# A macaron layer on eight cores: unread TensorE products in its serial stretches, score-first global attention, and reordered engine programs

**Trace summary.** One profiled execution on the slowest core, in us unless ns is written; L12 is line 12 of the kernel. 1 busy time (PEld: TensorE's weight loads), 2 busy tenths in 40 slices (PEclk: granted clock), 3 DMA queues, 4 the chain that ended last, 5 costly groups with the idle time before them and its releaser, 6 DMA issues. The chain is left out here.

```text
span 906.6 us, 36834 instructions; the slowest of 8 cores (894.6 to 906.6 us)
## 1 busy us (share of the span) xinstructions
PE 800.1 (88%) x14802; PEld 573.4 (63%) x14802; DVE 679.4 (75%) x1238; ACT 652.1 (72%) x1342; POOL 667.6 (74%) x1031
## 2 busy tenths in 40 slices
PE   5699999999999989999878957998899889899885
PEld 2377777777777767667653234666666666666664
DVE  5788898899889989989642065887788788788752
ACT  4588788788788788788746725767787678777762
POOL 4988889888878989988411047888888788788740
PEclk9878888888888999999988958999999999999996
DMA  8744244425435436232107001234325343252110
GB/s 249 213 137 130 72 127 125 127 64 149 130 87 154 122 87 172 78 80 60 50 1 234 1 1 48 72 88 120 103 72 148 85 123 97 72 148 67 48 50 9
DMA packets 56058, 90.70 MB, mean 100 GB/s; under 512 B 10064, under 2 KB 17232, under 8 KB 55888
## 3 DMA queue, kind: packets, MB, share of 16 engines
q1 hardware_dynamic: 55888, 88.34, 35.4%
HBM read 34.63 MB, written 9.63 MB: 49 GB/s over the span
## 5 line engine op out<-in xcount | busy, mean ns | idle before, releaser
L1259 POOL TENSOR_TENSOR rot<-t 128x512 f32<-128x512 f32 x168 | 213.6, 1273 | 52.4 <-DVE t L1062 50.2
L1298 POOL TENSOR_TENSOR qkn<-rot,rn 128x512 f32<-128x512 f32 x168 | 173.2, 1042 | 3.8 <-POOL rn L1280 0.2
L840 ACT ACTIVATE sq<-duo 128x512 f32<-128x512 f32 x168 | 100.8, 601 | 61.5 <-PE duo L549 59.9
L1061 DVE TENSOR_TENSOR t<-duo,table 128x512 f32<-128x512 f32 x168 | 115.0, 685 | 33.5 <-ACT sq L840 24.9
L581 PE MATMUL duo<-ident,qkn 128*128 128x128 f32 x672 | 107.5, 291 | 12.2 <-POOL qkn L1298 9.7
L547 PE MATMUL duo<-w_pair,in_hi 128*128 128x512 f16 x252 | 104.0, 413 | 14.7 <-DVE t L1062 8.4
L1062 DVE TENSOR_TENSOR t<-duo,table 128x512 f32<-128x512 f32 x168 | 114.1, 679 | 0.0
L581 PEld LDWEIGHTS duo<-ident,qkn 128*128 128x128 f32 x672 | 81.0, 150 | 39.1 <-issue 19.3
L548 PE MATMUL duo<-w_pair,in_hi 128*128 128x512 f16 x252 | 103.8, 412 | 1.3 <-issue 1.3
L549 PE MATMUL duo<-w_pair,in_lo 128*128 128x512 f16 x252 | 103.7, 412 | 0.0
L1068 DVE TENSOR_REDUCE n<-sq 128x16 f32<-128x1024 f32 x84 | 101.8, 1212 | 1.7 <-ACT sq L840 1.0
(11 more groups left out here) (158 smaller groups left out, 1648.3 us busy)
## 6 DMA issues: line engine op xcount, KB each, us to landing
arena<-arena SPq DMA_DIRECT2D x252, 128.0 KB
arena<-arena SPq DMA_DIRECT2D x168, 64.0 KB
w_stage<-in_wqkv SPq DMA_DIRECT2D x36, 256.0 KB, 5.2
w_split<-w_pair SPq DMA_DIRECT2D x36, 256.0 KB, 3.8
w_pair<-w_split SPq DMA_DIRECT2D x36, 256.0 KB, 3.7
lw<-in_layer_w SPq DMA_DIRECT2D x24, 256.0 KB, 4.0
lw<-in_layer_w SPq DMA_DIRECT2D x24, 170.5 KB, 4.5
lw<-in_layer_w SPq DMA_DIRECT2D x12, 192.0 KB, 5.3
```

The source lines that it names most:

```text
L1061: dve.tensor_tensor(t1[:, b, :].rearrange("p (h d) -> p h d", d=DH), src, cos, ALU.mult)
L1259: pool.tensor_tensor(rot[:, c, :], t1[:, c % 2, :], t2[:, c % 2, :], ALU.add).then_inc(pool_add, 1)
L1298: pool.tensor_tensor(qkn[:, c, :].rearrange("p (h d) -> p h d", d=DH), rot[:, c, :].rearrange("p (h d) -> p h d", d=DH), rn[:, c, :].unsqu ...
```

**Old kernel.**

| | before |
|---|---|
| time, median of 3 runs (range) | 903.06 us (901.75 to 904.25) |
| the profiled execution: its time; span of its slowest core | 908.36 us; 906.6 us |
| spans of the 8 cores | 894.6 to 906.6 us |
| PE busy, share of the span | 800.1 us, 88% |
| DVE, ACT, POOL busy | 679.4, 652.1, 667.6 us |
| clock granted to TensorE, mean of the core, lowest and highest core | 0.909 and 0.961 |
| first product of a projection in the stacks (L547, 128x512 f16), x252 | 104.0 us, 413 ns each |
| POOL rotary add (L1259), x168 | 213.6 us, 1273 ns each |

**Reference program.**

```python
def _L0_ffn_ref(x, ...):                      # HIDDEN 128, 6 layers, 16 heads of 64, window 32
    for i in range(DEPTH):
        x = attn_layer(shift_tokens(x), Wqkv[i], q_scale[i], k_scale[i], Wo[i]) + x
        x = ffn_layer(shift_tokens(x), ln_g[i], ln_b[i], W1[i], b1[i], W2[i], b2[i]) + x
    return x
...
def _L0_attn_ref(x, Wq, Wk, Wv, Wo):          # 16 heads of 8, every token sees all 512
    scores = jnp.einsum('bhqd,bhkd->bhqk', q, k) * SCALE
    w = jax.nn.sigmoid(scores)
    w = w / (w.sum(axis=-1, keepdims=True) + EPS)
    out = jnp.einsum('bhqk,bhkd->bhqd', w, v)
...
x = x + 0.5 * _L0_ffn_ref(_layernorm(x, axis=-1), ...)
x = x + _L0_attn_ref(_layernorm(x, axis=-1), ...)
x = x + 0.5 * _L0_ffn_ref(_layernorm(x, axis=-1), ...)
```

**Patch.**

- `unread_products` issues f16 products of 512 columns into `tr[0]`, whose result nothing reads. They stand before waits of TensorE for the last tile of either stack (`f_centre`, `f_var`, `f_rep`, `f_hidden`, `f_w2`, `o_turn`), in the norms after the first stack (`z_*`), and in the head of the second (`idle`, 38 of them).
- In the global attention the first scores stand ahead of projections 2 to 7, which follow units 1, 4 and 7; the copies of projections 2 to 7, of the values and of the collected outputs go from ScalarE to VectorE; ScalarE's sigmoid table is loaded ahead of its first copy.
- In both stacks pieces change places in the loops of TensorE, ScalarE, VectorE and GpSimd. Some of it only moves the boundary of a step (`exps(t, 0)`, `add_mask`, `add(t - 3, 3)`), some changes the order (`turn_qk(t - 2, 1)` ahead of `outputs(t - 3, 1, 0)`, `values` behind a further quarter of the scores, `sums(t)` a step earlier, GELU's table at the end of the step).

The diff, cut; `...` also stands for further reorderings and renamed semaphores of the same kind.

```diff
--- before.py
+++ after.py
@@ -327,6 +327,13 @@
+        def unread_products(pe, count, source):
+
+            for _ in range(count):
+                pe.matmul(tr[0][:, :], source[:, 0:P], source[:, 0:CH], start=True, stop=True)
+
+        parts = in_hi[:, :, :].rearrange("p q t -> p (q t)")
+
         def head_pe(pe, k):
@@ -363,18 +370,31 @@
                     n_centre(pe, 8 + s, resid2[:, tile(s)])
+                def idle(count):
+                    unread_products(pe, count, w_pair[:, 0, 0, :, :].rearrange("p k c -> p (k c)"))
+
+                pe.wait_ge(pair_loaded[0], 16 * NSPLIT)
+                idle(8)
                 project_out(0)
+                idle(5)
                 project_out(1)
+                idle(2)
                 centre(0)
+                idle(3)
                 project_out(2)
                 n_variance(pe, 8)
+                idle(3)
                 centre(1)
                 n_replicate(pe, 8)
+                idle(3)
                 centre(2)
                 n_variance(pe, 9)
+                idle(3)
                 n_replicate(pe, 9)
                 n_variance(pe, 10)
+                idle(4)
                 n_replicate(pe, 10)
+                idle(4)
         def head_act(act, k, high_in):
@@ -645,22 +665,30 @@
                     a = place(T)[2] * P
+                    if T == T_END - 1:
+                        unread_products(pe, 3, parts)
                     pe.wait_ge(dve_x1, tile_done(T))
...
                 def f_var(T):
+                    if T == T_END - 1:
+                        unread_products(pe, 2, parts)
                     pe.wait_ge(act_sqd, tile_done(T))
...
+                    if T == T_END - 1:
+                        unread_products(pe, 4, parts)
                     pe.wait_ge(act_xc, tile_done(T))
...
                     w1 = lw[:, place(T)[1] % 2, PAIRS * DIM:PAIRS * DIM + 2 * HID]
+                    if T == T_END - 1:
+                        unread_products(pe, 4, parts)
                     pe.wait_ge(act_xg, tile_done(T))
...
@@ -701,15 +733,23 @@
                     if k == 0 and last_tiles(T):
+                        if T == T_END - 1:
+                            unread_products(pe, 3, parts)
                         n_variance(pe, 4 + place(T)[2])
...
                     if k == 0 and last_tiles(T):
+                        if T == T_END - 1:
+                            unread_products(pe, 4, parts)
                         n_replicate(pe, 4 + place(T)[2])
+                        if T == T_END - 1:
+                            unread_products(pe, 2, parts)
...
                     if k == 1 and last_tiles(T):
+                        if T == T_END - 1:
+                            unread_products(pe, 5, parts)
                         s = place(T)[2]
...
@@ -735,17 +779,17 @@
                             outputs(t - 3, 0, 0)
-                        if in_stack(t - 7):
-                            z_replicate(t - 7)
+                        if in_stack(t - 2):
+                            turn_qk(t - 2, 0)
                         if in_stack(t - 4):
                             f_var(t - 4)
-                        if in_stack(t - 2):
-                            turn_qk(t - 2, 0)
                         if in_stack(t - 3):
                             outputs(t - 3, 0, 1)
+                        if in_stack(t - 2):
+                            turn_qk(t - 2, 1)
+                        if in_stack(t - 3):
                             outputs(t - 3, 1, 0)
                         if in_stack(t - 2):
-                            turn_qk(t - 2, 1)
                             turn_qk(t - 2, 2)
...
@@ -783,17 +824,20 @@
                             turn_qk(t, 2)
+                        if in_stack(t - 3):
+                            o_turn(t - 3)
+                        if in_stack(t + 1):
+                            project(t + 1, 1)
+                        if in_stack(t):
                             turn_qk(t, 3)
-                        if in_stack(t + 1):
-                            project(t + 1, 1)
                         if in_stack(t - 1):
...
                             scores(t, 0)
+                        if in_stack(t - 1):
+                            turn_out(t - 1, 1)
+                        if in_stack(t):
                             scores(t, 1)
-                        if in_stack(t - 1):
-                            turn_out(t - 1, 1)
-                        if in_stack(t):
                             scores(t, 2)
...
@@ -817,19 +859,20 @@
                             f_hidden(t - 1)
+                        if in_stack(t + 1):
+                            values(t + 1, 0)
                         if in_stack(t):
                             outputs(t, 0, 1)
-                        if in_stack(t + 1):
-                            values(t + 1, 0)
                         if in_stack(t - 1):
...
                         if in_stack(t + 1):
+                            values(t + 1, 1)
                             turn_qk(t + 1, 0)
-                            values(t + 1, 1)
-                            turn_qk(t + 1, 1)
                         if in_stack(t):
...
                             outputs(t, 1, 1)
+                        if in_stack(t + 1):
+                            turn_qk(t + 1, 1)
                         if in_stack(t + 2):
@@ -949,7 +992,10 @@
                     if n == TILES[0]:
-                        if in_stack(t):
+                        if in_stack(t + 2):
+                            squares(t + 2, 0)
+                        if in_stack(t):
+                            exps(t, 0)
                             exps(t, 1)
...
@@ -981,51 +1026,46 @@
                         if in_stack(t + 2):
+                            split_next(t + 2)
                             log_norm(t + 2, 0)
-                            split_next(t + 2)
                         if in_stack(t - 1):
                             next_high(t - 1)
+                        if in_stack(t + 2):
+                            store_v(t + 2, 0)
                         if in_stack(t):
...
                         if in_stack(t + 2):
+                            log_norm(t + 2, 1)
+                        if in_stack(t + 1):
+                            store_weights(t + 1)
+                        if in_stack(t + 2):
+                            store_v(t + 2, 1)
+                    else:
+                        if in_stack(t):
+                            f_gelu(t)
+                        if in_stack(t + 1):
+                            act.preload_act_table_set(TABLE_EXP)
+                        if in_stack(t + 2):
+                            log_norm(t + 2, 1)
+                        if in_stack(t + 1):
+                            store_prob(t + 1, 1)
+                        if in_stack(t + 2):
                             store_v(t + 2, 0)
-                        if in_stack(t + 1):
-                            store_weights(t + 1)
-                        if in_stack(t + 3):
-                            squares(t + 3, 0)
-                        if in_stack(t + 2):
-                            log_norm(t + 2, 1)
+                        if in_stack(t):
+                            next_high(t)
+                        if in_stack(t + 2):
                             store_v(t + 2, 1)
-                        if in_stack(t + 1):
-                            exps(t + 1, 0)
-                    else:
-                        if in_stack(t + 1):
-                            act.preload_act_table_set(TABLE_GELU)
-                        if in_stack(t - 4):
-                            o_copy(t - 4)
-                        if in_stack(t):
-                            f_gelu(t)
-                        if in_stack(t + 1):
-                            act.preload_act_table_set(TABLE_EXP)
-                        if in_stack(t + 2):
-                            log_norm(t + 2, 1)
-                        if in_stack(t + 1):
-                            store_prob(t + 1, 1)
-                        if in_stack(t):
-                            next_high(t)
-                        if in_stack(t + 2):
                             store_qk(t + 2, 0)
-                            store_v(t + 2, 0)
-                            store_v(t + 2, 1)
                             store_qk(t + 2, 1)
...
                             store_qk(t + 2, 2)
-                            store_qk(t + 2, 3)
                         if in_stack(t + 3):
                             squares(t + 3, 1)
+                        if in_stack(t + 2):
+                            store_qk(t + 2, 3)
                         if in_stack(t + 1):
...
@@ -1247,10 +1290,12 @@
                         if in_stack(t + 1):
+                            rotary(t + 1, 3)
                             norm2(t + 1, 1)
-                            rotary(t + 1, 3)
                         if in_stack(t - 1):
```

(116 more changed lines are left out.)

19 lines of the change are left out of this document (6 added, 13 removed).

**Forecast.** Inside the stacks it took the interlocking of TensorE, GpSimd and VectorE tiles as the bound, with most gains outside them. Terms 3 + 3 + 1 + 3 + 3 = 13 us, 903 to 890 us; 877 to 904 us in 8 of 10 cases.

**Effect.** The kernel now needs 3.3% less time.

| | before | after |
|---|---|---|
| time of the executions | 903.06 us (median of three) | 871.6 and 875.34 us, mean 873.5 |
| ratio after / before, 95% interval | | 0.9673 [0.9614, 0.9731], 29.5 us off |
| profiled execution: its time; slowest core's span | 908.36; 906.6 us | 871.6; 869.8 us |
| clock granted, mean of a core, lowest and highest core | 0.909 and 0.961 | 0.980 and 0.992 |

The account below looks back on a forecast made before the run.

Parts of the forecast that it names:

- the step that failed: Inside both stacks: reordered loops can only touch PE's 30 us of idle time in 300; 3 us off over 42 tiles.
- The last tile: In the last tile, unread products keep TensorE's clock up; 1 us off.
- The three terms for them: Unread products keeping the clock up: 3 us first stack's end and norms, 3 us second stack's head, 1 us last tile.
- the first 3 us: First stack's end and its norms: some 24 us of PE work at clock 0.80, of which 3 us come back.
- The head: Second stack's head: 13.62 us of PE work at clock 0.50, half at most on the path; 3 us off.
- The global attention: Global attention: earlier scores and copies on VectorE save at most 6 us, since PE is busy 34.55 us; 3 taken.
- ScalarE's floor: Global attention: 32 sigmoids of 824 ns, 26 us, are the least ScalarE needs; it is busy 31.17 of 41 us.

**Why the prediction was wrong.**

The kernel was forecast 13 us faster and became 29.5 us faster. The main cause is the reordering inside the two stacks, which the prediction took for a side effect: with the second stack's new order alone the kernel took 890.97 us against 902.39 (11.5 us off), with the first stack's alone 895.50 us (7.9 us off), together 19.4 of the 29.5 us if the two add. In the kernel after, which has both, the steps of the two stacks (tiles 4 to 24 and 25 to 41) take 6.2 and 8.2 us less.

**The reordered loops: the step that failed.** The prediction said that the reordering could only touch TensorE's 30 us of idle time in 300 and took 3 us for it; it measured 19.4 us. That 3 us was taken from a share of idle time and not from a chain; in the second stack the chain of a step does not run along TensorE alone. On core 1 VectorE's second rotary product waited 0.97 us in a step for the squares that ScalarE did behind a copy of transposed keys, and GpSimd's add waited 0.99 us for VectorE. VectorE in order of time (start, length, what, [idle before <- releaser]), core 1, before:

```profile
667.77 0.69 DVE L1061 TENSOR_TENSOR t<-duo,table 128x512 f32<-128x512 f32 x1
668.38 0.68 DVE L1062 TENSOR_TENSOR t<-duo,table 128x512 f32<-128x512 f32 x1
670.03 0.69 DVE L1061 TENSOR_TENSOR t<-duo,table 128x512 f32<-128x512 f32 x1 [0.97 <-ACT sq L840]
```

and after, where the squares stand ahead of that copy and the two pairs follow each other:

```profile
686.59 0.69 DVE L1105 TENSOR_TENSOR t<-duo,table 128x512 f32<-128x512 f32 x1 [0.63 <-issue]
687.20 0.68 DVE L1106 TENSOR_TENSOR t<-duo,table 128x512 f32<-128x512 f32 x1
687.88 0.69 DVE L1105 TENSOR_TENSOR t<-duo,table 128x512 f32<-128x512 f32 x1
688.49 0.68 DVE L1106 TENSOR_TENSOR t<-duo,table 128x512 f32<-128x512 f32 x1
```

The wait for the squares now stands ahead of the first pair and is 0.63 us long: the view names no releaser for it, but it ends 0.09 us after ScalarE's first square ended, in every step. With the two pieces named next put forward and nothing else there is none. A step of the second stack went from 18.38 to 17.89 us (17.84 with its loops alone), which is 7 to 8 us over the 15 steps. Putting only those two pieces forward, the projection on TensorE and the squares on ScalarE, gave 17.91 us, so they carry most of the shorter step; but the time fell by 3.4 us only: every fourth step, in which TensorE stalls within the scores, grew longer, and over the 15 steps that took back 5.3 of the 7 us in the median of the cores (VectorE's wait for the scores went from 2.7 to 13.2 us on one core). By the medians of the stages, the other 8 us of the second stack's new order came from the last tile (2.8 us more), from shorter stalled steps (4.5 us) and from the step itself (1 us); which of its further swaps shortened the stalled steps was not tried.

In the first stack the gain does run along TensorE, and only the size was off: with its new order alone, nothing else changed, tiles 4 to 24 took 5.25 us less (330.74 us against 335.99), 78% of what all loops of that stack gave there. TensorE's idle time in them fell from 26.5 to 18.6 us (median of the cores): 3.0 us of that are its wait for ScalarE's store of the values and 2.0 us its stalls with no releaser. With ScalarE's store of the values put forward instead, that wait went away, the wait for the exponentials grew from 10.0 to 15.8 us, and the tiles took no less (336.57 us against 335.99).

**The last tile.** The prediction put 1 us there, for the clock. It gave 6.6 us (4.4 in the last tile and 2.2 behind it): 3.5 us came with the second stack's loops alone and 3.4 us with the unread products alone. The order counts because VectorE's row sums stood behind a residual that waits for the last product of the tile before. VectorE in order of time on core 0, before:

```profile
871.93 0.72 DVE L1131 SCALAR_TENSOR_TENSOR xs<-ps,vec,x 64x128 f32<-64x128 f32 x2 [1.03 <-PE ps L676]
872.68 1.22 DVE L1086 TENSOR_REDUCE psumr<-prob 128x16 f32<-128x1024 f32 x1
...
874.28 1.29 DVE L1097 TENSOR_TENSOR o_tok<-sv_all,rsum 128x512 f32<-128x512 f32 x2
```

and after, with the sums in that wait:

```profile
850.69 1.21 DVE L1130 TENSOR_REDUCE psumr<-prob 128x16 f32<-128x1024 f32 x1
...
852.10 0.62 DVE L1175 SCALAR_TENSOR_TENSOR xs<-ps,vec,x 64x128 f32<-64x128 f32 x2
853.13 1.29 DVE L1141 TENSOR_TENSOR o_tok<-sv_all,rsum 128x512 f32<-128x512 f32 x2 [0.41 <-PE sv_all L642]
```

TensorE's wait for `o_tok` fell there from 2.44 to 0.62 us, and to 0.79 us with the loops alone.

**The unread products: the sum right, its parts not.** The three terms for them were 3 us (the first stack's end and the norms), 3 us (the second stack's head) and 1 us (the last tile), 7 together; alone they took 7.8 us off (893.35 and 895.77 us against 902.39). That the sums are so close is luck, since two of the terms missed in opposite directions. TensorE after, core 0: six products of the first stack's last tile at full clock, where they took 1.46 us before, the first projections of the global attention, and eight unread products in the place of the wait ahead of the first output product, 1.98 us before:

```profile
451.93 0.83 PE L697 MATMUL ps<-xg,lw 128*128 128x128 f32 x6
...
460.73 1.10 PE L1508 MATMUL sv_all<-xb,sq 128*128 128x512 f32 x2 [0.45 <-PEq L1440]
...
501.96 1.89 PE L333 MATMUL duo<-w_pair 128*128 128x512 f16 x8 [0.32 <-PEq L1481]
```

The same projections before, core 0, where the granted clock from 466 to 470 us was 0.50:

```profile
465.92 2.04 PE L1464 MATMUL sv_all<-xb,sq 128*128 128x512 f32 x2 [0.80 <-PEq L1396]
```

The granted clock of the end of the first stack rose from 0.80 to 0.95 and that of the second head from 0.50 to 0.87. The Trainium skill, page "TensorE: Matmul & The Clock Gate", part 1, tells of an idle level of 1.2 GHz and a busy one of 2.4 GHz that activity releases; the 1.46 and 0.83 us for the same six products agree with it.

With the unread products alone, from the last inverse deviation of the first stack to the first projection it took 11.5 us against 12.7 (median of the cores), and the first three groups of projections took 2.2 us against 4.3 on core 0. These 1.2 and 2.1 us lie in the stretch that the first 3 us were read from, so that term holds. The head missed: its chain, from the start of the first output product to the end of the last replicated norm, took 9.0 us against 9.6 on every core, 0.6 us for a forecast of 3. Before, TensorE waits 3.9 of these 9.6 us for VectorE and GpSimd (core 0), and after, unread products take some 6.5 of the 9.0 us. The last tile and what follows it gave 3.4 us where 1 was forecast.

**The global attention: about right.** The prediction took 3 us. The new order there was not run alone. Between the start of the first projection and the start of the last combination there lie 40.4 us on every core after. With the unread products alone, in which that stage has the old code, it is 42.1 or 42.2 us on five cores and 43.8 on three, 42.8 in the mean; before, it is 43.6 to 46.5 us. So the new order is worth 1.7 us at full clock and 2.35 us in the mean. The other 1.7 us on three cores are the clock: it falls there in the last projections (granted 0.58 from 475 to 479 us on core 1), and in the new order these run at full clock on every core. With the unread products alone, core 1 and core 0:

```profile
474.95 2.08 PE L1504 MATMUL ps<-xb,sq 128*128 128x512 f32 x2
...
479.67 1.13 PE L1504 MATMUL ps<-xb,sq 128*128 128x512 f32 x2
```

Why the clock falls on these three cores only is not shown. The 2.3 us that the three runs told above (11.5, 7.9 and 7.8 us) leave of 29.5 agree with the mean. The 26 us that the prediction took as ScalarE's floor are 32 times 824 ns; the sigmoids overlap a little, and its row has 24.5 us of busy time. The sigmoids are unchanged, 32 of 813 ns against 824, but wait longer for TensorE (10.1 us against 3.2), and TensorE is busy 32.17 of 35 us, so TensorE is the limit, as the prediction read it:

```profile
L1585 ACT ACTIVATE w_stage<-duo 128x768 f32<-128x768 f32 x32 | 24.5, 813 | 10.1 <-PE duo L1528 10.1
```

**What to carry to other kernels.**

Before sizing a reordering in a repeated step, follow one step of the trace across all engines and multiply the wait that closes the chain by the number of steps, as an upper bound: here a wait of 0.97 us in a step gave 0.5 us, while other waits grew (VectorE's for the scores from 2.7 to 12.0 us over some 14 steps on core 1), and that was still worth 7 to 8 us over 15 steps, more than any one of the serial stretches that the change's description names. A swap that shortens the chain is worth its full size only if the next wait behind it has room; here the two swaps that made the step 0.47 us shorter gave 3.4 us of time, because the stalled steps grew by 5.3 us. Products that nobody reads, put into waits of TensorE in serial stretches, kept the clock up here and gave 7.8 us; they paid in the projections, in the norms ahead of them and in the last tile, and hardly in the head, though its clock rose from 0.50 to 0.87.

**What was not expected of the hardware.**

TensorE stops in the middle of a run of small products, with no semaphore to wait for, and mostly at the same place of the program: in three kernels (the kernel before, the one with the second stack's new order alone, and the one with only two of its pieces put forward) a run of 64 scores is cut with 13 left, mostly in every fourth step of the second stack, for 0.3 to 2.2 us. A row with the second stack's new order alone, core 1:

```profile
613.40 0.34 PE L594 MATMUL sv_all<-kT,qT 64*32 64x64 f32 x13 [1.38 <-issue]
```

In the kernel after the cut lies elsewhere (15 left of the run), and its longest stalls on core 1 were 1.67, 0.63 and 0.62 us; the sum of what steps exceed their median is 3.47 us, the least of all kernels (with three such steps among the 15 instead of four). With the unread products alone, whose second stack has the loops of before behind a longer program, the cut lies at 15 left too.

The place in the program points to the supply of instructions, and the DMA records of the traces bear it out. The instruction queue moved 1.93 MB in 118 packets before, 16 KB each, and these packets begin some 6.6 us apart. Of the 577 stalls of TensorE of at least 0.5 us without a releaser within the two stacks (100 to 430 and 540 to 860 us, all cores of the eight traces), 95% end 2.2 to 3.2 us after such a packet began, a window that by chance would take some 15% of them, and in before all 76 end 2.2 to 3.4 us after one. The Trainium skill, page "Runtime: NRT & Kernel Launch", section "Instruction fetch mechanics", says that an engine's instructions come in blocks of 16 KiB, and that the cost of crossing a block is mostly hidden; the packet size agrees, and so does it that before has fewer than ten such stalls on a core, on the average, for some 100 packets in these stretches. Why these few packets cost a stall and the others do not is not shown.
